# Attention: parts stored in eight copies instead of twelve and loaded in four pieces, and the sums, reciprocals, factors and values moved for two tiles at once

### What is the reference?

```python
def _L0_xattn_ref(q, k, v, gamma):          # q = layernorm(x), k = v = ctx, each (64, 64, 256)
    h = 8
    qh = q.reshape(B, h, 8, 256); kh = k.reshape(B, h, 8, 256); vh = v.reshape(B, h, 8, 256)
    qk = jnp.einsum('bhdq,bhdl->bhql', qh, kh) * scale
    sm = jax.nn.softmax(qk, axis=-1)
    ret = jnp.einsum('bhql,bhdl->bhdq', sm, vh)
    return gamma * ret.reshape(B, 64, 256)

x = x + tanh(g_xattn[0]) * _L0_xattn_ref(_layernorm(x), ctx, ctx, gamma)
x = x + tanh(g_ffn[0]) * ternary_ffn(_layernorm(x))
x = x + tanh(g_xattn[1]) * linear_recurrent_attention(_layernorm(x), ctx, ...)
x = x + tanh(g_ffn[1]) * mixture_of_lora_ffn(_layernorm(x), ...)
```

### What was edited?

The parts of a tile are stored in eight copies: the six parts in the order query hi, mid, lo, context lo, mid, hi, and query hi and context hi once more at the ends. Two DMAs store them. Each half of `pack` is loaded in two pieces, so four loads a tile: one reads copies 1 to 3 against 4 to 6, the other 0 to 2 against 5 to 7. The six pairs of parts are the same. The values, the numerators, the sums, their reciprocals and the factors are moved for a pair of tiles j at once, in lines of twice the length. `num`, `factor` and `v_in` hold one pair each. VectorE's reciprocal of pair j stands in its tile 2j + 6, behind the third of the eight maxima; that of tile T stood in tile T + 4, behind the fifth. The semaphores' counts follow.

```diff
                 for dst, src in ((x, t["x_dram"]), (ctx_sb, t["ctx_dram"])):
                     sp.dma_start(dst[:, a:b, :], src[:, a:b, :]).then_inc(sem(f"rows_in{g % ROWS}"), 16)
 
-            def load_values(T):
-                at_least(sp, sem("v_copied"), T)
-                sp.dma_start(v_in, t["values_dram"][T]).then_inc(sem("v_in"), 16)
+            def load_values(j):
+                at_least(sp, sem("v_copied"), 2 * j)
+                sp.dma_start(v_in, t["values_dram"][j]).then_inc(sem("v_in"), 16)
 
             def store_parts(T):
                 u = T % 2
                 sp.wait_ge(sem("parts"), 2 * T + 2)
                 if T >= 2:
-                    sp.wait_ge(sem(f"pack_in{(T - 2) % SLOTS}"), 32 * ((T - 2) // SLOTS + 1))
+                    sp.wait_ge(sem(f"pack_in{(T - 2) % SLOTS}"), 64 * ((T - 2) // SLOTS + 1))
                 done = sem(f"parts_out{u}")
-                for k in range(2):
-                    p0, p1 = parts[:, u, 3 * k:3 * k + 3, :], parts[:, u, 3 * k:3 * k + 2, :]
-                    if k == 0:
-                        p0, p1 = (parts[:, u, i:i + 1, :].to_broadcast([P, c, D]) for i, c in ((0, 3), (1, 2)))
-                    sp.dma_start(parts_dram[u, k, 0:3].rearrange("t r l -> r t l"), p0).then_inc(done, 16)
-                    sp.dma_start(parts_dram[u, k, 3:5].rearrange("t r l -> r t l"), p1).then_inc(done, 16)
-                sp.dma_start(parts_dram[u, :, 5].rearrange("k r l -> r k l"), parts[:, u, 2:4, :]).then_inc(done, 16)
+                sp.dma_start(parts_dram[u, 1:7].rearrange("t r l -> r t l"), parts[:, u, :, :]).then_inc(done, 16)
+                sp.dma_start(parts_dram[u, 0:8:7].rearrange("t r l -> r t l"), parts[:, u, 0:6:5, :]).then_inc(done, 16)
 
             def load_pack(T):
                 u, s = T % 2, T % SLOTS
-                sp.wait_ge(sem(f"parts_out{u}"), 80 * (T // 2 + 1))
+                sp.wait_ge(sem(f"parts_out{u}"), 32 * (T // 2 + 1))
                 at_least(sp, sem("s2_head"), PER_TILE * (T - SLOTS + 1))
                 if T < SLOTS:
                     sp.wait_ge(sem("pack_ones"), T + 1)
+                terms = parts_dram[u].rearrange("t (d b r) l -> b t d (r l)", d=DH, b=2)
                 for b in range(2):
-                    src = parts_dram[u].rearrange("k t (d b r) l -> b (t d) k (r l)", d=DH, b=2)[b]
-                    sp.dma_start(pack[64 * b:64 * b + 48, s, :, :, :].rearrange("p k h l -> p k (h l)"), src
-                                 ).then_inc(sem(f"pack_in{s}"), 16)
+                    for at, first, apart in ((0, 1, 3), (24, 0, 5)):
+                        src = bass.AP(terms.tensor, terms[b, first].offset,
+                                      [[P * D, 3], [2 * HEADS * D, DH], [apart * P * D, 2], [1, HEADS * D]])
+                        sp.dma_start(pack[64 * b + at:64 * b + at + 24, s, :, :, :].rearrange("p k h l -> p k (h l)"), src
+                                     ).then_inc(sem(f"pack_in{s}"), 16)
 
             def load_maxima(T):
                 sp.wait_ge(sem("neg_rows"), T + 1)
...
                     sp.dma_start(pack[64 * b + 48:64 * b + 50, T % SLOTS, 0, :, :],
                                  neg_rows[32 * b:32 * b + 32, T % 2, :]).then_inc(sem(f"neg_in{T % 2}"), 16)
 
-            def store_pv(T):
-                u = T % 2
-                sp.wait_ge(sem("pv_sb"), 2 * T + 2)
-                if T >= 2:
-                    sp.wait_ge(sem(f"num_in{u}"), 16 * (T // 2))
+            def store_pv(j):
+                u = j % 2
+                sp.wait_ge(sem("pv_sb"), 4 * j + 4)
+                if j >= 2:
+                    sp.wait_ge(sem("num_in"), 16 * (j - 1))
                 for w in range(2):
-                    sp.dma_start(pv_dram[u, :, w], pv_sb[:, u, w, :]).then_inc(sem(f"pv_out{u}"), 16)
-                at_least(sp, sem("inverse"), T - 1)
-                sp.dma_start(den[:, u, :], bass.AP(pv_sb, (8 * 4 + 2 * u) * D, [[16 * 4 * D, 8], [D, 2], [1, D]])
+                    sp.dma_start(pv_dram[u, :, w], pv_sb[:, u, w, :, :].rearrange("p t l -> p (t l)")
+                                 ).then_inc(sem(f"pv_out{u}"), 16)
+                at_least(sp, sem("inverse"), j - 1)
+                sp.dma_start(den[:, u, :], bass.AP(pv_sb, (8 * 8 + 4 * u) * D, [[16 * 8 * D, 8], [1, 4 * D]])
                              ).then_inc(sem(f"den_in{u}"), 16)
 
-            def store_inverse(T):
-                u = T % 2
-                sp.wait_ge(sem("gained"), T + 1)
-                if T >= 2:
-                    sp.wait_ge(sem(f"factor_in{u}"), 16 * (T // 2))
-                sp.dma_start(inverse_dram[u].rearrange("(p c) -> p c", c=32), inverse[:, u, :]
+            def store_inverse(j):
+                u = j % 2
+                sp.wait_ge(sem("gained"), j + 1)
+                if j >= 2:
+                    sp.wait_ge(sem("factor_in"), 16 * (j - 1))
+                sp.dma_start(inverse_dram[u].rearrange("(p c) -> p c", c=64), inverse[:, u, :]
                              ).then_inc(sem(f"inverse_out{u}"), 16)
 
-            def load_ratio(T):
-                u = T % 2
-                sp.wait_ge(sem(f"pv_out{u}"), 32 * (T // 2 + 1))
-                at_least(sp, sem("x_done"), T - 1)
-                sp.dma_start(num[:, u, :], t["num_dram"][u]).then_inc(sem(f"num_in{u}"), 16)
-                sp.wait_ge(sem(f"inverse_out{u}"), 16 * (T // 2 + 1))
-                src = inverse_dram[u].rearrange("(r l) -> r l", l=D).unsqueeze(0).to_broadcast([DH, 2 * HEADS, D])
-                sp.dma_start(factor[:, u, :], src).then_inc(sem(f"factor_in{u}"), 16)
+            def load_ratio(j):
+                u = j % 2
+                sp.wait_ge(sem(f"pv_out{u}"), 32 * (j // 2 + 1))
+                at_least(sp, sem("x_done"), j)
+                sp.dma_start(num, t["num_dram"][u]).then_inc(sem("num_in"), 16)
+                sp.wait_ge(sem(f"inverse_out{u}"), 16 * (j // 2 + 1))
+                src = inverse_dram[u].rearrange("(r l) -> r l", l=2 * D).unsqueeze(0).to_broadcast([DH, 2 * HEADS, 2 * D])
+                sp.dma_start(factor, src).then_inc(sem("factor_in"), 16)
 
             load_rows(0)
             sp.dma_start(ident[:, :], t["ident_dram"]).then_inc(sem("ident_in"), 16)
...
                              (t["g"][:, 4:5], t["gamma0_dram"]), (t["g"][:, 5:6], t["decay_dram"])):
                 sp.dma_start(dst, src).then_inc(sem("gains_in"), 16)
             load_rows(2)
-            for m in range(-5, TILES + 2):
+            for m in range(-5, TILES + 3):
+                j = m // 2
                 if 0 <= m + 1 < TILES:
                     load_maxima(m + 1)
-                if 0 <= m - 2:
-                    store_inverse(m - 2)
+                if m % 2 == 0 and 0 <= j - 2:
+                    store_inverse(j - 2)
                 if 0 <= m + 4 < TILES:
                     load_pack(m + 4)
-                if 0 <= m - 2:
-                    load_ratio(m - 2)
+                if m % 2 == 0 and 0 <= j - 2:
+                    load_ratio(j - 2)
                 if m == -3:
                     for u in range(2):
                         sp.dma_start(vT[:, u, :, :, :, :].rearrange("p a b h c -> p (a b h c)"), t["blank_dram"]
                                      ).then_inc(sem("vT_in"), 16)
-                if 0 <= m - 1 < TILES:
-                    store_pv(m - 1)
+                if m % 2 == 0 and 0 <= j - 1 < TILES // 2:
+                    store_pv(j - 1)
                 if 0 <= m + 5 < TILES:
                     store_parts(m + 5)
-                if 0 <= m + 2 < TILES:
-                    load_values(m + 2)
+                if m % 2 == 0 and 0 <= j + 1 < TILES // 2:
+                    load_values(j + 1)
                 if 4 <= m + 9 < TILES and (m + 9) % 2 == 0:
                     load_rows((m + 9) // 2 + 1)
 
...
                                         ).then_inc(sem("neg_parts"), 1)
 
             def copy_values(T):
-                pool.wait_ge(sem("v_in"), 16 * (T + 1))
+                pool.wait_ge(sem("v_in"), 16 * (T // 2 + 1))
                 if T < 2:
                     pool.wait_ge(sem("vT_in"), 32)
                 at_least(pool, sem("pv_done"), 4 * (T - 1))
                 dst = vT[:, T % 2, :, :, :, :].rearrange("p a b (i g w) c -> p (a b i) g w c", g=2, w=2)
-                src = v_in.rearrange("p (r g w d) -> p r g w d", g=2, w=2, d=DH)
+                src = v_in[:, T % 2, :].rearrange("p (r g w d) -> p r g w d", g=2, w=2, d=DH)
                 for g in range(2):
                     last = nc.gpsimd.tensor_copy(dst[:, :, g, :, 16 * g:16 * g + DH], src[:, :, g, :, :])
                 last.then_inc(sem("v_copied"), 1)
 
-            def gain(T):
-                pool.wait_ge(sem("inverse"), T + 1)
-                if T == 0:
+            def gain(j):
+                pool.wait_ge(sem("inverse"), j + 1)
+                if j == 0:
                     pool.wait_ge(sem("gain0"), 1)
```

(81 more changed lines are left out.)

### What did one profiled run look like?

The page is one execution under the profiler, slowest core; times in us unless marked ns, Lnnn a source line. Parts: engine busy times, 40 slices in busy tenths (PEclk is TensorE's granted clock), DMA queues, the critical chain, the costliest instruction groups (busy, mean ns, idle before and its releaser), DMA issues. The chain is left out here.

```text
span 1478.7 us, 24542 instructions
## 1 busy us (share of the span) xinstructions
PE 1228.2 (83%) x8860; PEld 591.0 (40%) x8932; DVE 1019.8 (69%) x1914; ACT 695.6 (47%) x1166; POOL 636.6 (43%) x902
## 2 busy tenths in 40 slices
PE   1786778888894336998998998998998998998988
PEld 0232223233232223445445445445445444444435
DVE  6886768888743666588587578677668668668434
ACT  1586667878784033722722731641641641551221
POOL 6555565666423121551551451452353353353141
PEclk9998888999997666999999999999999999999999
DMA  7888988888823000000000000000000000000000
GB/s 185 216 219 228 235 214 198 215 208 212 191 71 107 14 15 1 12 3 15 2 14 15 1 15 15 1 16 0 16 15 1 15 15 1 16 15 1 15 1 15
DMA packets 106682, 102.15 MB, mean 69 GB/s; under 512 B 18369, under 2 KB 93634, under 8 KB 106306
## 3 DMA queue, kind: packets, MB, share of 16 engines
q1 hardware_dynamic: 105266, 94.02, 24.9%
q10 hardware_dynamic: 1296, 6.55, 1.4%
HBM read 60.70 MB, written 38.80 MB: 67 GB/s over the span
## 5 line engine op out<-in xcount | busy, mean ns | idle before, releaser
L597 DVE TENSOR_REDUCE neg_max<-s 128x4 f32<-128x1024 f32 x256 | 298.2, 1209 | 27.3 <-PE s L634 26.5
L1305 PE MATMUL X<-a_masked,area 128*128 128x512 bf16 x1334 | 303.3, 379 | 0.5
L546 ACT ACTIVATE probs<-s 128x512 f32<-128x512 f32 x512 | 277.9, 604 | 54.2 <-PE s L629 50.4
L629 PE MATMUL s<-area 50*128 50x256 bf16 x1024 | 185.6, 289 | 66.0 <-DVE neg_max L597 50.4
L634 PE MATMUL s<-area 48*128 48x256 bf16 x1024 | 185.3, 301 | 35.9 <-DMA area<-parts_scratch 26.7
L1041 DVE TENSOR_TENSOR gated<-sil,X 128x512 f32<-128x512 f32 x112 | 76.8, 686 | 174.0 <-ACT sil L921 173.6
L1305 PEld LDWEIGHTS X<-a_masked,area 128*128 128x128 bf16 x1344 | 130.3, 98 | 152.0
L1305 PE MATMUL X<-xT_hi,area 128*128 128x512 bf16 x533 | 163.0, 381 | 24.7 <-DVE gated L1041 23.2
L921 ACT ACTIVATE sil<-X 128x512 f32<-128x512 f32 x112 | 66.9, 597 | 236.3 <-PE X L1305 236.3
L658 PE MATMUL pv<-probs,area 128*32 128x256 f32 x2048 | 173.5, 413 | 0.3 <-ACT probs L546 0.3
L629 PEld LDWEIGHTS s<-area 50*128 50x128 bf16 x1024 | 70.7, 98 | 211.7 <-DVE neg_max L597 105.2
(11 more groups left out here) (188 smaller groups left out, 2062.3 us busy)
## 6 DMA issues: line engine op xcount, KB each, us to landing
area<-parts_scratch SPq DMA_DIRECT2D x64, 384.0 KB, 6.1
parts_scratch<-parts SPq DMA_DIRECT2D x64, 192.0 KB, 4.4
parts_scratch<-parts SPq DMA_DIRECT2D x96, 128.0 KB, 4.4
pv_scratch<-pv_sb SPq DMA_DIRECT2D x64, 128.0 KB
area<-in_values_dram SPq DMA_DIRECT2D x32, 128.0 KB, 3.9
area<-pv_scratch SPq DMA_DIRECT2D x32, 128.0 KB
area<-inverse_scratch SPq DMA_DIRECT2D x32, 128.0 KB
h<-summaries SPq DMA_DIRECT2D x32, 128.0 KB
```

What stands on the lines that cost most here:

```text
L546: nc.scalar.activation(probs[:, i % PROBS, :, :].rearrange("p a q -> p (a q)"), s2[:, place_of_head[i] % 3, :], ACT.Exp, scale=SCALE).then ...
L597: nc.vector.tensor_reduce(neg_max[:, T % 2, :, h, :], s1[:, 2 * (n % 2):2 * (n % 2) + 2, :].rearrange("p b (m l) -> p b m l", m=2), AX.X, ...
L629: last = nc.tensor.matmul(s2[:, r % 3, k * D:(k + 1) * D], second[rows2, 1, k * P:(k + 1) * P], second[rows2, 0, :], start=True, stop=True)
L1305: last = mm(out, lhs[a], rhs[b], start=start and i == k == 0, stop=stop and 3 * i + k == n - 1, skip_group_check=True)
```

### What were the times without the change?

| | |
|---|---|
| median of 3 runs | 1491.36 us (1483.19 to 1491.96) |
| the profiled execution's own time | 1480.48 us |
| its span in the trace | 1478.7 us, mean granted clock 0.938 |
| busy over the span | PE 1228.2, VectorE 1019.8, ScalarE 695.6, GpSimd 636.6 us |
| DMA | 106682 packets, 102.15 MB |

### What did the forecast say?

The prediction took a VectorE-TensorE loop, with VectorE's wait for the sums, to bound the attention: 12.9 - 11.3 = 1.6 us over some 27 tiles, 43 us, so 1491 - 43 = 1448 us, range 1425 to 1475.

### Did it help?

The edit cost 0.56% of the run time.

The changed kernel takes 1494.85 us (median of 10 runs, 1491.05 to 1496.57); the kernel before, measured beside it, 1486.89 us. The ratio is 1.0056, with a 95% interval of 1.0041 to 1.0072: about 8 us slower, where 43 us less were forecast. The profiled execution's span is 1494.6 us against 1478.7. The traced execution of the kernel before is a short one (1480.48 us, 6.4 us under the median of 1486.89), so of the 16 us between the two traces only about half is the change.

What follows compares the result with a forecast made beforehand.

Steps and rivals of the forecast that it cites:

- VectorE's wait for the sums: Attention, before VectorE's reciprocal: 84.9 us in 28 waits, 3.0 us a tile, nearly all forecast to go.
- the pace of the best stretch: Attention, 27 maxima in 37 us, 11.0 us a tile at full clock; with remaining waits, forecast as 11.3 us a tile.
- ScalarE's 57.5 us of waits: Attention: ScalarE waits 57.5 us for what GpSimd computes after its own 121.2 us wait for the factors.
- A third less of the parts stored: Attention's part stores: eight copies for twelve, in 2 DMAs for 5; no separate time given.
- The strongest way to the other side: SyncE queue, four loads and bunched pair transfers: parts late, 0.7 us a tile more, ending at 1510 us; slower given 0.03.
- Start and end cancel: Ends of the attention: start gains a little from fewer stores, end loses about as much through the last pair's chain.

### Why was the prediction wrong?

The main cause: the change took VectorE's wait for the sums out of the loop that had set the pace, and the next wait, which it had made longer, set it instead. GpSimd does the add of a pair, which waits in order for the factors' load, ahead of a later tile's rate; ScalarE needs this rate before it goes on with exponentials, and TensorE needs those. With the rate put ahead of the add and nothing else touched, the changed kernel takes 1460.0 us instead of 1494.9, 0.981 (0.978 to 0.984) of the kernel before: 35 us hang on that one wait, and without it the change is a gain of 1.9%.

- *VectorE's wait for the sums is what holds the kernel before, and the change removes it.* Right in both parts, as far as the runs show. It fell from 84.9 us in 28 waits to two at the very end, 31.4 us in all. With the same exchange of rate and add made in the kernel before, the time stayed at 1487.4 us (0.9996, 0.9976 to 1.0015), though ScalarE's waits for the rate fell from 57.5 to 19.9 us, so these did not hold it; VectorE's is the one that was left, at 91.7 us.
- *What then holds a tile is the pace of the best stretch, 11.0 us and a little, so 11.3 us.* This step failed. The floor itself is real: every second tile takes 10.75 us. The other takes 14.6 to 17.2 us in the later part of the attention, with a wait of ScalarE of 2.7 to 5 us in it, and up to 21 us in the earlier part. From ScalarE's first copy of maxima (there is one a tile) to its last there are 31 tiles: 37.7 to 431.1 us before, 12.7 us each, and 37.3 to 444.0 us after, 13.1 us each. That is 1.8 us above the forecast 11.3 us, and over 31 tiles 56 us. The two traces, 16 us apart where 43 us less were forecast, miss by 59 us, so nearly all of it lies here; between the medians the miss is 51 us. The stall over the rate is 35 us of this. Even with the rate put ahead of the add the tiles took 11.9 us each and the kernel 1460.0 us, 12 us above the forecast 1448: so 11.3 us was too low for another reason as well, and that one stays open.
- *ScalarE's 57.5 us of waits go along with VectorE's.* They were read as a consequence, and this is the error inside the failed step. They were a second chain with little slack, hidden beside the first. They rose to 71.3 us, 5.1 us each instead of 2.5. Three delays on their way grew: the reciprocals are stored behind SyncE's load of the maxima, which now waits for ScalarE (47.9 us from 74 to 407 us, 1.6 before); the factors' load, 256 KB for 128, takes 6.5 to 11.7 us from its issue to the multiplication while parts are loaded ahead of it, where it took 4.7 to 8.2; and multiplication and addition go over two tiles (2.6 us for 1.5) ahead of the rate. What each of the three adds was not measured apart. The four loads of parts are not the reason: with the pairs alone and the old stores and two loads these waits were 78.4 us and the kernel took 1502.3 us, 1.0085 (1.0057 to 1.0113).
- *A third less of the parts stored.* Real and small: what is written to DRAM fell from 38.80 to 30.41 MB over the whole program, and with the new stores and loads alone the kernel took 1473.5 us, 0.989 (0.986 to 0.992). The whole volume of the transfers was not what set the pace: in the stretch from 333 to 370 us the DMA share fell from 0.88 to 0.61 and the pace still dropped. The Trainium skill's page "Perfetto Trace Analysis" says in its section "Roofline" that a kernel is bound by latency, by stalls and dependencies, if its matmul utilization and its HBM utilization are both low. Here the trace agrees on one side at most: 173 GB/s moved at a DMA share of 0.61, but TensorE was busy for 29.2 of the 37.0 us, at a granted clock of 0.84. That a stall held these tiles is shown by the exchange of rate and add.
- *The strongest way to the other side: SyncE's list brings the parts late, by the four loads and the bunched transfers.* The sign came out this way and the reason did not. The new stores and the four loads together saved 14.5 us on the kernel before. What SyncE's order delayed were the factors. With reciprocals and factors issued ahead of maxima and parts, ScalarE's waits fell to 31.2 us, waits for parts and values took their place, and the time was 1492.7 us, the same as before within the interval.
- *Start and end cancel.* The start does not move (37.7 and 37.3 us at the first copy). The end costs about 3 us: from the last copy of maxima to the last multiplication it is 30.7 us before (431.1 to 461.8) and 34.0 after (444.0 to 478.0). Of the 16.2 us by which the attention ends later in the trace, 12.9 had come up by the last copy.

### What carries over to other kernels?

When a wait is to be taken out of a loop over several in-order engines, look for the next chain with little slack before counting the gain down to the floor of the best stretch: here 57.5 us of another engine's waits stood in the same view, and they were not a shadow of the first. Where transfers are made larger and rarer, each of them takes longer (here 6.5 to 11.7 us for a pair's factors where a tile's took 4.7 to 8.2), and an engine that waits for one in order holds all that stands behind the wait. So put everything that others need ahead of such a wait in the engine's list. The Trainium skill's page "DMA: Bandwidth & Descriptors", in its rules for kernel authors, says to issue a DMA early and to wait on its semaphore late; the exchange of rate and add is the second half of this. It was worth 35 us in the changed kernel and nothing in the kernel before, where another wait ended later.

### What did the runs show that was not expected?

- While the maxima ran, the factors' load took 6.5 to 11.7 us from its issue to the start of the multiplication in the changed kernel (247.05 to 255.07 for one pair), for 256 KB, although the DMA engines were less busy than before. The small store of the reciprocals, 32 KB, landed after 1.6 us in the median. The Trainium skill's page "DMA: Bandwidth & Descriptors", in its section on latency, speaks of a fixed cost of a DMA of about 2 us; the store agrees with it, and the load's time, which also holds the moving of its 256 KB, is far over it. Four loads of parts (768 KB) and the numerators (256 KB) are issued just ahead. For the last four pairs, when no parts are loaded any more, the same load took 4.4 to 5.6 us, and with the factors issued ahead of the parts 4.3 to 7.0 us for the first twelve pairs. So some 2 to 6 us of it go with the parts ahead (an estimate, from the ends of these ranges). Even so the sum of GpSimd's waits for the factors fell by only 27 us with that order, and SyncE stood 57.8 us from 74 to 407 us until the reciprocals had landed.
- The kernel before can be read as a loop of latencies. In the timeline of the kernel before, which the two blocks below show, the gain of one tile (GpSimd, 230.24) releases the store of the reciprocals (SyncE, 230.56), behind which the next tile's sums are issued (235.56), for the next reciprocal (VectorE, 242.50) and the next gain (242.93), 12.7 us later, which is its mean pace. Pairs run this loop half as often. That this is why VectorE's wait vanished was not shown: the change also put the reciprocal later in VectorE's list, and the wait vanished too when each reciprocal was only moved later and nothing was paired.

```profile
230.24 0.29 POOL L477 TENSOR_SCALAR inverse<-inverse,gain 128x32 f32<-128x32 f32 x1 [0.87 <-DVE inverse L574]
...
242.93 0.29 POOL L477 TENSOR_SCALAR inverse<-inverse,gain 128x32 f32<-128x32 f32 x1
```

```profile
230.56 0.34 SPq L371 DMA_DIRECT2D inverse_scratch<-inverse  x1
...
235.56 0.62 SPq L363 DMA_DIRECT2D den<-pv_sb  x1
```

- A reciprocal moved later in VectorE's list, tile by tile, made the kernel 4.8% slower (1556.4 us), the largest effect of any edit here, although it removed the wait that had held the kernel. The part of it that belongs to SyncE's wait for the numerators was not measured apart.
